# Three closing stages in one block, tile results stored by pairs, and a rotation ahead of gathers

## The chip, the cores and the metric

The kernel runs on one core of one Trainium2 chip. The metric is the device time of one execution in microseconds (us). Five engines run their own instruction streams and meet only at semaphores: TensorE (PE, matrix products and transposes), VectorE (DVE), ScalarE (ACT), GpSimd (POOL) and SyncE (SP). In this kernel SP issues all plain DMAs and POOL all indirect ones (gathers and scatters by a list of rows). Each engine works strictly in the order of its program, so what stands behind a waiting instruction waits too.

## What is computed

The input x has 8 sequences of 512 rows with 128 columns, float32. Six residual blocks follow each other, each on a layer norm of x:

```python
x = x + 0.5 * moe(layernorm(x))        # 8 experts, the best 2 for each row, SiLU gate, hidden 256
x = x + attention16(layernorm(x))      # 16 heads of width 8, rotary embedding, no mask
x = x + 0.5 * moe(layernorm(x))        # the same weights again
x = x + 0.5 * lowrank_ffn(layernorm(x))    # 128 -> 32 -> 512, gelu, 512 -> 32 -> 128
x = x + causal_attention(layernorm(x))     # one head of width 128
x = x + 0.5 * lowrank_ffn(layernorm(x))    # the same weights again
```

## The kernel before, in words

A unit is one sequence: 512 rows as four tiles of 128. Every stage runs over the 8 units, software-pipelined by hand: each engine has a function `iteration(t)` that does some steps of unit t and earlier steps of units t+1, t+2 and so on. `t.after(k)` is unit t+k, or nothing where there is none. `skewed` calls it from t = -lead to n + lag - 1, with the middle in a loop.

**Stage `sort`** (`sort_stage`, about 0 to 202 us) is the first expert block. `Sorter` picks two experts for each row, POOL scatters the rows to lists by expert in DRAM (`moe_a_sorted_x`), and 72 tiles of 128 rows (`TILES`) go through their expert. For each SP iteration n (sort_stage's `sync` block) SP issues `experts.load(n + 6)`, a read of 64 KB at an address that it first loads from a table (L2314, L2315), and `experts.store(n - 3)`, a write of 64 KB (L2321) once ACT has copied that tile's result out of PSUM (L2330). At n = 0, 8, ..., 56 it also issues two stores of split weights (L1927). There are 8 input buffers and 8 result buffers (`WAYS`). PE takes tile n+2's transpose (L2219) in its iteration n, so a load is used four PE iterations after the SP iteration that issues it.

**Stage `heads`** (`heads_stage`, about 202 to 890 us) combines those results, does the attention of 16 heads and the routing of the second expert block, and then runs the second set of 72 tiles. An iteration t has 64 steps k. DVE does `combine_first` for unit t+3 at steps 18 and 20 and `combine_second` at 22 and 23, `statistics` at 30 and 32, `normalise` at 36. `combine_first` (L2400) waits until all eight gathers of that unit have landed. PE makes the query and key products of unit t+2 (L1081, steps Q, QR, K, KR; for t = -1 these are 6, 9, 21, 24); DVE multiplies them by cosine (L1313) and sine (L1317); POOL adds the two (`rotated`, L973), ACT takes the rounded part (`hi`, L1274), POOL the rest (`lo`, L975). Each unit has two such rotations, n = 0 for the queries and n = 1 for the keys. ACT's `neg_max` of unit 0 (L1246) stands behind ACT's first `hi` of unit 1, and PE's key product of unit 1 waits for that `neg_max`. `norm.root` is POOL's reciprocal square root (L86, L89) from DVE's statistics; `normalise` (L98) waits for it.

POOL's order at t = -2 ends with the gathers of unit 2 (8 indirect DMAs, L2384). At t = -1 it is: 8 gathers of unit 3; both rotations of unit 1 (`rope`); `root` of unit 2. At t = 0: 8 gathers of unit 4, `root` of unit 3.

Scores (L1050, for ACT's exponential) and scores for the maximum (L1069, for DVE's L1306) share three PSUM buffers in turn, so PE, ACT and DVE proceed in lock step there.

**Stages `ffn_a`, `causal`, `ffn_b`** (`ffn_stage`, `causal_stage`, `ffn_stage`; about 890 to 1125 us) are the last three blocks, each with its own `nc.Block`. A block ends when all its engines are done, after its last store has landed, and the next one's loads start behind it. In an ffn stage the engines' orders in iteration t are:

- PE: `hid` of unit t (L307), `out` of t-1 (L314), `rank` of t+1 (L320), `low` of t (L327), the transposes of t+2 (L108)
- ACT: four gelus of t (L343), the rounded half of `rank` of t+1 (L351, `rank_hi`), `low` of t (L354), `xt` of t+2 (L357)
- DVE: in ffn_a first `combine` of t+2 (L2400, L2410); statistics of t+2 (L69, L79); `y` of t-1 (L373); `normalise` of t+2 (L98); in ffn_a `xb` of t+1 (L381); the rest half of `rank` of t+1 (L386, `rank_lo`)
- POOL: `root` of t+2; in ffn_b `xb` of t+1 (L294)

PE's `hid` of t+1 waits for `rank_lo`, and in program order it stands behind the transposes of t+2, which wait for `normalise` of t+2.

Of the kernel before, what the change touches and what calls it, by code (L numbers as in the profile page):

```python
# [4 lines left out]

# [11 lines left out]
P = 128  # L17
B, T, D = 8, 512, 128
NT = T // P
# [92 lines left out]

class Unit:
# [11 lines left out]


def skewed(engine, iteration, lead, lag=0, n=B, ways=2):

    first, last = max((lag + ways - 1) // ways, 1), (n - lead) // ways
    for t in range(-lead, ways * first):
        iteration(Unit(t // ways, t % ways, n, ways))
    with engine.Fori(first, last) as pair:
        for k in range(ways):
            iteration(Unit(pair, k, n, ways))
    for t in range(ways * last, n + lag):
        iteration(Unit(t // ways, t % ways, n, ways))

# [90 lines left out]
def ffn_stage(nc, name, src, dst, const, w, routed=None):  # L230

    with ExitStack() as ctx:
        sb = lambda n, s, d=F32: ctx.enter_context(nc.sbuf_tensor(f"{name}_{n}", s, d))
        ps = lambda n, s: ctx.enter_context(nc.psum_tensor(f"{name}_{n}", s, F32))
        sem = lambda n: ctx.enter_context(nc.semaphore(f"{name}_{n}"))
        xt_ps = ps("xt_ps", [P, T])
        norm = Combined(nc, ctx, name, src, const, xt_ps, *routed) if routed else \  # L240
            Norm(nc, ctx, name, src, const, xt_ps)
        xt = [sb(f"xt{k}", [P, T]) for k in range(2)]
        xb = [sb(f"xb{k}", [P, NT, D]) for k in range(2)]
        rank = [sb(f"rank{k}", [P, T], F32R) for k in range(2)]
        hid = [sb(f"hid{c}", [P, T]) for c in range(FC)]
        low = [sb(f"low{k}", [P, T]) for k in range(2)]
        y = [sb(f"y{k}", [P, NT, D]) for k in range(2)]
        rank_ps = ps("rank_ps", [P, T])
        hid_ps = [ps(f"hid_ps{c}", [P, T]) for c in range(FC)]
        low_ps = ps("low_ps", [P, T])  # L250
        out_ps = ps("out_ps", [P, NT, D])
        xt_copied, rank_done, rank_hi, rank_lo = [sem(n) for n in ("xt_copied", "rank_done", "rank_hi", "rank_lo")]
        hid_done, gelu_done, low_done, low_copied = [sem(n) for n in ("hid_done", "gelu_done", "low_done", "low_copied")]
        out_done = sem("out_done")
        xb_done = [sem(f"xb_done{k}") for k in range(2)]
        y_done = [sem(f"y_done{k}") for k in range(2)]
        y_stored = [sem(f"y_stored{k}") for k in range(2)]

        xb_loaded = [sem(f"xb_loaded{k}") for k in range(2)]
        bias = w["b2_half"][:].unsqueeze(1).to_broadcast([P, NT, D])  # L260
        src_v = src.rearrange("b (i p) d -> b p i d", p=P)
        dst_v = dst.rearrange("b (i p) d -> b p i d", p=P)

        with nc.Block() as block:
            @block.sync
            def _(sp):
                def iteration(t):
                    if at := t.after(3):
                        if routed:
                            norm.load(sp, at)  # L270
                            norm.fetch(sp, at)
                        else:
                            norm.load(sp, at, norm.xn_done)
                    if not routed and (at := t.after(1)):

                        sp.wait_ge(y_done[at.par], at.pair)
                        sp.dma_start(xb[at.par][:], src_v[at.u]).then_inc(xb_loaded[at.par], 16)
                    if at := t.after(-1):
                        sp.wait_ge(y_done[at.par], at.pair + 1)
                        sp.dma_start(dst_v[at.u], y[at.par][:]).then_inc(y_stored[at.par], 16)  # L280

                skewed(sp, iteration, lead=3, lag=1)

                for par in range(2):
                    sp.wait_ge(y_stored[par], 16 * (B // 2))

            @block.gpsimd
            def _(pool):
                def iteration(t):
                    if at := t.after(2):  # L290
                        norm.root(pool, at)
                    if not routed and (at := t.after(1)):
                        pool.wait_ge(xb_loaded[at.par], 16 * (at.pair + 1))
                        nc.gpsimd.tensor_tensor(xb[at.par][:], xb[at.par][:], bias, ALU.add).then_inc(  # L294
                            xb_done[at.par], 1)

                skewed(pool, iteration, lead=2)

            @block.tensor
            def _(pe):  # L300
                def iteration(t):
                    if at := t.after(0):

                        pe.wait_ge(rank_lo, at.u + 1)
# [25 lines left out]
                    if at := t.after(2):  # L330

                        norm.transpose(pe, at)

                skewed(pe, iteration, lead=2, lag=1)

            @block.scalar
# [2181 lines left out]
```

## Time and profile before

| what | value |
|---|---|
| median of 3 runs | 1122.41 us (1121.52 to 1136.16) |
| the profiled execution | 1127.11 us, of which 1125.3 us are the span of the profile |
| PE busy | 869.7 us (77%), 5072 instructions |
| DVE busy | 796.9 us (71%) |
| ACT busy | 581.4 us (52%) |
| POOL busy | 395.1 us (35%) |
| mean granted TensorE clock | 0.923 |

How to read it: shares of busy time are averages over stages with different limits, so they don't say what an edit is worth. In a row of a timeline the bracket gives how long the engine had been idle before the group, and whose work ended that idle time. A row with "x4" is four instructions in a run, and its second number is then the time from the first one's start to the last one's end. "SPq" is the sequencer of SyncE issuing DMAs. The granted clock is 1.00 at 2.4 GHz and 0.50 at 1.2 GHz.

### The profile page before, as it was taken

What the parts mean: (1) busy time and instruction counts of PE and PEld (TensorE: products, weight loads), DVE (VectorE), ACT (ScalarE), POOL (GpSimd) and SP (SyncE); (2) the same over time, 40 slices, a digit from 0 to 9 for tenths busy, and PEclk for the clock granted to TensorE, in tenths of its full rate; (3) what the DMA queues carried; (4) which work ended last, traced back from release to release, by engine and by line L of the source; (5) the groups of instructions that cost most, each with busy time, mean ns of one, the idle gap of its engine ahead of it and who ended that gap; (6) DMA issues with size and microseconds to landing.
All of it is one profiled execution on the core that took longest, in us unless ns stands there. A gap on an engine that the chain in (4) does not pass through costs nothing. (4 is left out here: it accounts for less than half of the span.)

```text
span 1125.3 us, 19013 instructions
## 1 busy us (share of the span) xinstructions
PE 869.7 (77%) x5072; PEld 489.2 (43%) x5072; DVE 796.9 (71%) x2174; ACT 581.4 (52%) x1138; POOL 395.1 (35%) x443
## 2 busy tenths in 40 slices
PE   3369999134889898988889988887899457599767
PEld 3257777111223333333333333336788333366534
DVE  5766654577888798888987787656766478277564
ACT  1236656501566566656666666664445245355456
POOL 2777200565323162524131230315765311111033
PEclk9999999566899899989999998989999868799979
DMA  8534333244414242433333240512332233111033
GB/s 252 122 106 159 113 111 99 80 112 110 111 48 122 60 122 60 116 85 87 86 80 84 50 113 2 189 42 63 93 88 82 85 122 93 57 48 47 28 116 109
DMA packets 128608, 105.54 MB, mean 94 GB/s; under 512 B 23296, under 2 KB 111872, under 8 KB 128256
## 3 DMA queue, kind: packets, MB, share of 16 engines
q1 hardware_dynamic: 120064, 86.94, 28.3%
q0 software_dynamic: 8448, 17.45, 4.8%
q8 instruction: 44, 0.72, 0.3%
q14 instruction: 52, 0.43, 0.1%
HBM read 58.55 MB, written 45.25 MB: 92 GB/s over the span
## 5 line engine op out<-in xcount | busy, mean ns | idle before, releaser
L1306 DVE TENSOR_REDUCE heads_row_max<-heads_ring_ps 128x2 f32<-128x1024 f32 x256 | 311.4, 1222 | 69.4 <-PE heads_ring_ps L1069 68.7
L1228 ACT ACTIVATE heads_prob<-heads_ring_ps 128x1024 f32<-128x1024 f32 x256 | 257.5, 1023 | 153.8 <-PE heads_ring_ps L1050 151.4
L1069 PE MATMUL heads_ring_ps<-heads_kx,heads_qx 64*128 64x512 f32 x512 | 114.6, 447 | 50.2 <-ACT heads_prob L1228 29.4
L1038 PE MATMUL heads_value_ps<-heads_prob,heads_vx 128*32 128x512 f32 x1024 | 144.6, 638 | 5.7 <-ACT heads_prob L1228 5.5
L1050 PE MATMUL heads_ring_ps<-heads_qx,heads_kx 64*128 64x512 f32 x512 | 127.9, 500 | 10.1 <-DVE heads_row_max L1306 10.1
L1050 PEld LDWEIGHTS heads_ring_ps<-heads_qx,heads_kx 64*128 64x128 f32 x512 | 49.8, 193 | 142.4 <-issue 88.9
L2384 POOL DMA_INDIRECT heads_result<-moe_a_sorted_y,moe_a_tables_back x64 | 62.0, 968 | 100.1 <-POOLq L2445 80.7
L1493 POOL DMA_INDIRECT moe_b_sorted_x<-route_xn,route_at_now x64 | 62.1, 970 | 95.0 <-DVE route_at_now L1631 77.2
L1069 PEld LDWEIGHTS heads_ring_ps<-heads_kx,heads_qx 64*128 64x128 f32 x512 | 51.4, 196 | 84.7 <-issue 42.7
L2184 POOL DMA_INDIRECT moe_b_sorted_y<-heads_before,moe_b_expert_place x72 | 69.2, 961 | 35.7 <-issue 23.9
L1870 POOL DMA_INDIRECT moe_a_sorted_x<-sort_xn,moe_a_tables_at x64 | 63.3, 990 | 28.6 <-issue 18.6
L2340 DVE TENSOR_TENSOR sort_tile_h<-sort_tile_silu,sort_up_ps 128x256 f32<-128x256 f32 x72 | 30.3, 421 | 47.8 <-ACT sort_tile_silu L2239 45.4
L2239 ACT ACTIVATE heads_x<-heads_ring_ps 128x256 f32<-128x256 f32 x72 | 27.7, 384 | 66.1 <-PE heads_ring_ps L2204 65.9
L973 POOL TENSOR_TENSOR heads_rotated<-heads_by_cos,heads_by_sin 128x512 f32<-128x512 f32 x16 | 20.5, 1283 | 117.5 <-DVE heads_by_sin L1317 117.3
L2227 PE MATMUL heads_ring_ps<-experts_down,heads_xn 128*128 x288 | 48.5, 291 | 9.3 <-DVE heads_before L2288 6.5
L2258 DVE TENSOR_TENSOR heads_x<-heads_x,heads_ring_ps 128x256 f32<-128x256 f32 x72 | 30.2, 419 | 27.7 <-ACT heads_x L2239 27.0
L2227 PE MATMUL sort_y_ps<-experts_down,sort_tile_ht 128*128 x288 | 47.0, 286 | 0.6 <-ACT sort_tile_y L2330 0.6
L2239 ACT ACTIVATE sort_tile_silu<-sort_up_ps 128x256 f32<-128x256 f32 x72 | 27.7, 384 | 35.2 <-PE sort_up_ps L2204 35.2
L2227 PEld LDWEIGHTS heads_ring_ps<-experts_down,heads_xn 128*128 128x128 f32 x288 | 38.1, 192 | 16.6 <-issue 15.6
L2227 PEld LDWEIGHTS sort_y_ps<-experts_down,sort_tile_ht 128*128 128x128 f32 x288 | 37.6, 190 | 4.6 <-issue 3.5
L2202 PE MATMUL sort_up_ps<-sort_hi,sort_tile_hi 128*128 x72 | 35.7, 495 | 2.8 <-DVE sort_tile_lo L2345 2.8
L1038 PEld LDWEIGHTS heads_value_ps<-heads_prob,heads_vx 128*32 128x32 f32 x1024 | 20.4, 109 | 39.7 <-issue 28.6
(349 smaller groups left out, 1831.6 us busy)
## 6 DMA issues: line engine op xcount, KB each, us to landing
heads_qx<-heads_spilled SPq DMA_DIRECT2D x128, 64.0 KB, 2.4
heads_kx<-heads_spilled SPq DMA_DIRECT2D x128, 64.0 KB, 2.4
heads_spilled<-heads_hi SPq DMA_DIRECT2D x48, 128.0 KB
heads_result<-moe_b_sorted_x SPq DMA_DIRECT2D x72, 66.0 KB, 1.9
sort_tile_x<-moe_a_sorted_x SPq DMA_DIRECT2D x72, 64.0 KB, 1.8
moe_a_sorted_y<-sort_tile_y SPq DMA_DIRECT2D x72, 64.0 KB, 1.7
heads_spilled<-heads_lo SPq DMA_DIRECT2D x32, 128.0 KB
ffn_a_result<-moe_b_sorted_y SPq DMA_DIRECT2D x8, 512.0 KB, 4.1
```

The costliest lines, as they stand in the source:

```text
L1038: last = nc.tensor.matmul(value_ps[32 * j:32 * j + 32, :], vx[at.par][:, c, 4 * g + j, :], prob[2 * (s % 2) + j // 2][:, j % 2, :], start= ...
L1050: last = nc.tensor.matmul(ring_ps[score_turn(at, n) % 3][:, low, :], rows(kx[at.par], head)[:, c * P:(c + 1) * P], rows(qx[at.par], head), ...
L1069: last = nc.tensor.matmul(ring_ps[max_turn(at, n) % 3][:, low, :], rows(qx[at.par], head)[:, tile * P:(tile + 1) * P], rows(kx[at.par], he ...
L1228: nc.scalar.activation(prob[n % 4][:], ring_ps[score_turn(now, n) % 3][:], ACT.Exp, scale=float(DH) ** -0.5).then_inc(exp_done, 1)
L1306: nc.vector.tensor_reduce(row_max[:, q, :, slot % 2, tile], ring_ps[max_turn(at, n) % 3][:], AX_X, ALU.max).then_inc(row_max_done, 1)
L1493: nc.gpsimd.indirect_dma_start(slots["x"], bass.IndirectOffsetOnAxis(ap=w["at_now"][par][:, i, j:j + 1], axis=0), w["xn"][par][:, i, :], N ...
L1870: self.nc.gpsimd.indirect_dma_start(self.slots["x"], bass.IndirectOffsetOnAxis(ap=self.r["at"][:, n, j:j + 1], axis=0), self.xn[n // NT][: ...
L2184: self.nc.gpsimd.indirect_dma_start(self.slots["y"], bass.IndirectOffsetOnAxis(ap=self.place[at.par][:, 0:1], axis=0), self.y[at.par], Non ...
L2202: nc.tensor.matmul(self.up_ps[k], self.hi[k], self.w["hi"][:, one, :], start=True, stop=False)
L2227: last = nc.tensor.matmul(self.y_ps, self.ht[at.par % 2][:, c, :], self.w["down"][:, bass.ds(expert * 2 + c, 1), :], start=(c == 0), stop= ...
L2239: nc.scalar.activation(self.silu[at.par % 2], self.up_ps[at.par % 2][:, 0:HID], ACT.Silu).then_inc(self.silu_done, 1)
L2384: self.nc.gpsimd.indirect_dma_start(self.result[at.par][:, i, j, :], None, self.slots["y"], bass.IndirectOffsetOnAxis(ap=self.r["back"][:, ...
```

## The change

1. **sort**: the eight result buffers become four of double size, `tile_y{k}` [128, 2, 128]. SP stores two tiles with one DMA of 128 KB (packets stay 512 B, the length of a row), at even n only, so 36 stores in place of 72. ACT's copy into a buffer waits for the store of the pair that last used it.
2. **heads**, POOL only: 4 of the 8 gathers of unit 2 stay at t = -2. At t = -1 the order is: rotation n = 0 of unit 1; the other 4 gathers of unit 2; rotation n = 1 of unit 1; the 8 gathers of unit 3; `root` of unit 2. No instruction is added or removed.
3. **ffn_a, causal, ffn_b** become `ffn_part`, `causal_part`, `ffn_part`, each a set of five functions, run by one `tail_stage` in one block. `in_turn` counts t through all three: the iteration of a part that ends and of the part that begins are called one after the other on each engine. `causal` begins with its iteration -2 behind ffn_a's iteration 6, and ffn_b with -2 behind causal's 6. The eight PSUM banks are shared. SP's loads of a later part wait for the stores of the same rows (`stored`), and the first write to the shared output bank waits for the last `y` of the part before (`last_out`).
4. **in both ffn parts**: on DVE `rank_lo` of t+1 moves ahead of `normalise` of t+2 (and of `xb`).
5. The block of the last stages has `no_gpsimd_drain=True`.

```diff
@@ ffn_part, vector(dve, t) @@
         if at := t.after(-1):
             ...
             nc.vector.tensor_tensor(y[at.par][:], out_ps, xb[at.par][:], ALU.add).then_inc(y_done[at.par], 1)
+        if at := t.after(1):
+            dve.wait_ge(rank_hi, at.u + 1)
+            nc.vector.tensor_tensor(rank[at.par][64:P, :], rank_ps[64:P, :],
+                                    rank[at.par][64:P, :].bitcast(F32), ALU.subtract).then_inc(rank_lo, 1)
         if at := t.after(2):
             norm.normalise(dve, at)
         if routed and (at := t.after(1)):
             ...                                    # xb
-        if at := t.after(1):
-            dve.wait_ge(rank_hi, at.u + 1)
-            nc.vector.tensor_tensor(rank ...).then_inc(rank_lo, 1)
@@ ffn_part and causal_part, sync(sp, t) @@
         if at := t.after(3):
+            sp.wait_ge(stored[at.par], 16 * (at.pair + 1))
             norm.load(sp, at, ...)
@@ the three parts in one block @@
+def in_turn(engine, iteration, lead):
+    away = Unit(-B, 0, B)
+    unit = lambda t: Unit(t // 2, t % 2, B)
+    t = -lead
+    for part in range(3):
+        while t < part * B + 2:
+            iteration(unit(t), unit(t - B), unit(t - 2 * B))
+            t += 1
+        units = [away, away, away]
+        with engine.Fori(1, (B - lead) // 2) as pair:
+            for k in range(2):
+                units[part] = Unit(pair, k, B)
+                iteration(*units)
+        t = part * B + (B - lead) // 2 * 2
+    while t < 3 * B + 1:
+        iteration(unit(t), unit(t - B), unit(t - 2 * B))
+        t += 1
+
+def tail_stage(nc, srcs, dst, const, w_ffn, w_causal, routed):
+    with ExitStack() as ctx:
+        banks = [ctx.enter_context(nc.psum_tensor(f"tail_bank{k}", [P, T], F32)) for k in range(8)]
+        a = ffn_part(nc, ctx, "ffn_a", srcs[0], srcs[1], const, w_ffn, banks, routed=routed)
+        c = causal_part(nc, ctx, "causal", srcs[1], srcs[2], const, w_causal, banks, a.y_stored, a.y_done)
+        b = ffn_part(nc, ctx, "ffn_b", srcs[2], dst, const, w_ffn, banks, c.y_stored, c.y_done)
+        with nc.Block(no_gpsimd_drain=True) as block:
+            ...                                    # on each engine: a's step of t, then c's of t-8, then b's of t-16
@@ heads_stage, gpsimd, iteration(t) @@
-                    if (at := t.after(4)) and at.u != 2:
+                    if (at := t.after(4)) and at.u not in (2, 3):
                         norm.gather(pool, at, (0, 1) if at.u == 1 else (0, 1, 2, 3))
                     ...
-                    if (at := t.after(2)) and at.u < 2:
+                    if (at := t.after(2)) and at.u == 0:
                         rope(at)
+                    if at and at.u == 1:
+                        rope(at, (0,))
+                        norm.gather(pool, t.after(3), (2, 3))
+                        rope(at, (1,))
+                        norm.gather(pool, t.after(4), (0, 1, 2, 3))
                     if at := t.after(3):
                         norm.root(pool, at)
                     ...                            # t = -2, after the two memsets:
-                        norm.gather(pool, t.after(4), (0, 1, 2, 3))
+                        norm.gather(pool, t.after(4), (0, 1))
@@ sort_stage, sync @@
-                    if n >= 3:
+                    if n >= 3 and n % 2 == 0:
                         experts.store(sp, n - 3)
@@ Gathered.store @@
-        sp.dma_start(self.slots["y"][n * P:(n + 1) * P, :], self.y[at.par]).then_inc(self.y_stored[at.par], 16)
+        rows = self.slots["y"][(n - 1) * P:(n + 1) * P, :].rearrange("(k p) d -> p k d", p=P)
+        sp.dma_start(rows, self.both_y[at.par // 2][:]).then_inc(self.y_stored[at.par // 2], 16)
@@ macaron_kernel @@
-        ffn_stage(nc, "ffn_a", between[1], between[2], const, w_ffn, (r_b, slots_b))
-        causal_stage(nc, "causal", between[2], between[3], const, w_causal)
-        ffn_stage(nc, "ffn_b", between[3], out, const, w_ffn)
+        tail_stage(nc, between[1:4], out, const, w_ffn, w_causal, (r_b, slots_b))
```

## Rows read from the trace of the kernel before

**Rows 1.** Timeline of SP's queue in the sort stage: start us, us, engine, line.

```profile
54.01 6.31 SPq L2315 DMA_DIRECT2D sort_tile_x<-moe_a_sorted_x  x6
...
173.38 0.34 SPq L2315 DMA_DIRECT2D sort_tile_x<-moe_a_sorted_x  x1
...
176.17 0.34 SPq L2315 DMA_DIRECT2D sort_tile_x<-moe_a_sorted_x  x1
...
177.74 0.34 SPq L2315 DMA_DIRECT2D sort_tile_x<-moe_a_sorted_x  x1
```

**Rows 2.** Tile query, PE's last product per tile, two windows; one wait (us, times).

```profile
L2204 PE MATMUL sort_up_ps<-sort_lo,sort_tile_hi x22: 389/397/401, 75.7 to 108.9; 128*128 x22
...
L2204 PE MATMUL sort_up_ps<-sort_lo,sort_tile_hi x49: 389/396/405, 108.9 to 195.5; 128*128 x49
...
PE sort_tile_xt_ps L2219 <- DMA sort_tile_x<-moe_a_sorted_x: 5.8, 9, 1.1
```

**Rows 3.** Timeline of PE, one tile to the next, late in sort.

```profile
191.24 0.39 PE L2204 MATMUL sort_up_ps<-sort_lo,sort_tile_hi 128*128 x1
...
192.71 0.39 PE L2204 MATMUL sort_up_ps<-sort_lo,sort_tile_hi 128*128 x1
```

**Rows 4.** Timeline of POOL at the start of heads, with idle time and releaser.

```profile
264.36 0.95 POOL L2384 DMA_INDIRECT heads_result<-moe_a_sorted_y,moe_a_tables_back  x1 [0.30 <-issue]
...
277.16 1.27 POOL L975 TENSOR_TENSOR heads_lo<-heads_rotated,heads_hi 128x512 fp32r<-128x512 f32 x1 [0.73 <-ACT heads_hi L1274]
279.62 0.20 POOL L86 TENSOR_TENSOR heads_var<-heads_mv,eps 128x4 f32<-128x4 f32 x1 [1.19 <-DVE heads_mv L79]
```

**Rows 5.** Timeline of DVE in the same stretch.

```profile
255.22 0.69 DVE L1317 TENSOR_TENSOR heads_by_sin<-heads_misc_ps,heads_sin 128x512 f32<-128x512 f32 x1
...
260.35 0.61 DVE L2400 SCALAR_TENSOR_TENSOR heads_before<-heads_result,moe_a_tables_gate,heads_before 128x128 f32<-128x128 f32 x2
...
269.68 0.69 DVE L1313 TENSOR_TENSOR heads_by_cos<-heads_misc_ps,heads_cos 128x512 f32<-128x512 f32 x1 [5.92 <-PE heads_misc_ps L1081]
...
280.97 1.26 DVE L98 TENSOR_SCALAR heads_xn<-heads_x,heads_mv,heads_rstd 128x128 f32<-128x128 f32 x4 [1.43 <-POOL heads_rstd L89]
```

**Rows 6.** Timeline of PE, the score that waits for DVE's maximum.

```profile
283.28 0.79 PE L1050 MATMUL heads_ring_ps<-heads_qx,heads_kx 64*128 64x512 f32 x2 [2.43 <-DVE heads_row_max L1306]
```

**Rows 7.** Timelines of DVE, PE and ACT inside ffn_a.

```profile
947.04 1.11 DVE L98 TENSOR_SCALAR ffn_a_xn<-ffn_a_x,ffn_a_mv,ffn_a_rstd 128x128 f32<-128x128 f32 x4 [0.68 <-POOL ffn_a_rstd L89]
...
926.30 2.07 PE L307 MATMUL ffn_a_hid_ps<-ffn_a_rank,ffn_v_stack 128*128 128x512 f32 x4 [0.65 <-DVE ffn_a_rank L386]
...
931.82 0.59 ACT L351 CAST ffn_a_rank<-ffn_a_rank_ps 128x512 fp32r<-128x512 f32 x1 [2.27 <-PE ffn_a_rank_ps L320]
```

**Rows 8.** Timelines of PE and ACT inside ffn_b.

```profile
1080.20 2.07 PE L307 MATMUL ffn_b_hid_ps<-ffn_b_rank,ffn_v_stack 128*128 128x512 f32 x4 [0.33 <-DVE ffn_b_rank L386]
...
1101.03 1.21 PE L307 MATMUL ffn_b_hid_ps<-ffn_b_rank,ffn_v_stack 128*128 128x512 f32 x4
...
1105.71 0.66 PE L108 MATMUL ffn_b_xt_ps<-ident,ffn_b_xn 128*128 128x128 f32 x4 [0.60 <-DVE ffn_b_xn L98]
...
1104.02 0.59 ACT L351 CAST ffn_b_rank<-ffn_b_rank_ps 128x512 fp32r<-128x512 f32 x1
```

**Rows 9.** Timelines of DVE, PE and ACT at the two stage changes.

```profile
961.95 0.69 DVE L386 TENSOR_TENSOR ffn_a_rank<-ffn_a_rank_ps,ffn_a_rank 64x512 fp32r<-64x512 f32 x1
...
974.73 0.87 DVE L69 BATCH_NORM_STATS2 causal_stats<-causal_x 128x6 f32<-128x128 f32 x4 [5.36 <-DMA causal_x<-between]
...
978.70 1.11 PE L108 MATMUL causal_xt_ps<-ident,causal_xn 128*128 128x128 f32 x4 [10.06 <-DVE causal_xn L98]
...
989.25 0.37 ACT L566 ACTIVATE causal_prob<-causal_score_ps,causal_neg_max 128x128 f32<-128x128 f32 x1
...
1055.57 1.13 DVE L641 SCALAR_TENSOR_TENSOR causal_y<-causal_out_ps,causal_inv_sum,causal_res 128x128 f32<-128x128 f32 x4 [2.42 <-PE causal_out_ps L510]
...
1064.39 1.13 DVE L641 SCALAR_TENSOR_TENSOR causal_y<-causal_out_ps,causal_inv_sum,causal_res 128x128 f32<-128x128 f32 x4 [2.43 <-PE causal_out_ps L510]
```

More of the change, by code:

```diff
@@ L124, in after @@
         return Unit(pair, par, self.n, self.ways)
[L127 to L138, printed above, removed]
 def unrolled(iteration, lead, lag=0, n=B, ways=2):
@@ new lines, in causal_part, with sync, gpsimd @@
+    y_done = [sem(f"y_done{k}") for k in range(2)]
+    y_stored = [sem(f"y_stored{k}") for k in range(2)]
+    dst_v = dst.rearrange("b (i p) d -> b p i d", p=P)
+    def sync(sp, t):
+        if at := t.after(3):
+            sp.wait_ge(stored[at.par], 16 * (at.pair + 1))
+            norm.load(sp, at, res_copied)
+        if at := t.after(0):
+            sp.wait_ge(y_done[at.par], at.pair + 1)
+            sp.dma_start(dst_v[at.u], y[at.par][:]).then_inc(y_stored[at.par], 16)
+    def gpsimd(pool, t):
+        if at := t.after(2):
+            norm.root(pool, at)
+            pool.wait_ge(norm.xn_done[at.par], at.pair + 1)
+            pool.wait_ge(y_done[at.par], at.pair)
+            pool.sem_inc(copying, 1)
+            nc.gpsimd.tensor_copy(res[at.par][:], norm.x[at.par][:]).then_inc(res_copied[at.par], 1)
@@ new lines, in score, with prob_transpose @@
+    def score(pe, at, i):
+        pe.wait_ge(exp_done, at.u * NT + max(i - 1, 0))
+        n = (i + 1) * P
+        nc.tensor.matmul(score_ps[i % 2][:, 0:n], q[at.par][:, i * P:n], k_[at.par][:, 0:n],
+                         start=True, stop=True).then_inc(score_done, 1)
+    def prob_transpose(pe, at, i):
+        pe.wait_ge(exp_done, at.u * NT + i + 1)
+        pe.wait_ge(prob_t_copied, at.u * NT + max(i - 1, 0))
+        for j in range(i + 1):
+            last = nc.tensor.transpose(prob_t_ps[i % 2][:, j, :], prob[i][:, j * P:(j + 1) * P],
+                                       const["ident"][:])
+        last.then_inc(prob_t_done, 1)
@@ new lines, in scalar @@
+    def scalar(act, t):
+        now, nxt = t.after(0), t.after(1)
+        if now:
+            exponential(act, now, 0)
+            exponential(act, now, 1)
+        if nxt:
+            act.wait_ge(q_done, nxt.u + 1)
+            nc.scalar.activation(q[nxt.par][:], qv_ps[:], ACT.Identity, bias=w["bq"][:, 0:1],
+                                 scale=SCALE).then_inc(q_copied, 1)
+        if now:
+            exponential(act, now, 2)
+            copy_prob_t(act, now, 0)
+            copy_prob_t(act, now, 1)
+            exponential(act, now, 3)
+            for i in (2, 3):
+                copy_prob_t(act, now, i)
+        if ahead := t.after(2):
+            act.wait_ge(norm.xt_done[ahead.par], ahead.pair + 1)
+            nc.scalar.copy(xt[ahead.par][:], xt_ps[:]).then_inc(xt_copied, 1)
@@ L967, in _, with rope @@
             def _(pool):
-                def rope(at):
-                    for n in range(2):
+                def rope(at, which=(0, 1)):
+                    for n in which:
                         pool.wait_ge(sin_done, at.u * 2 + n + 1)
```

592 lines of the change are left out of this document (278 added, 314 removed).

## The prediction, made before the changed kernel was run

> **What bounds the kernel now.** The page's busy shares name no bound (PE 77%, DVE 71%), so I read three stretches that the change touches, each in the timelines engine by engine, looking for who waits last.
>
> First SP's queue in the sort stage. From tile to tile SP's loads are 1.57 us apart where it also issues a store, 2.79 us where the two weight stores stand between (1.22 us more), while six loads without a store took 6.31 us, that is (6.31 - 0.34) / 5 = 1.19 us each [rows 1]. So a store costs the queue 0.38 us. PE's tiles are (108.9 - 75.7) / 21 = 1.58 us apart at first and (195.5 - 108.9) / 48 = 1.80 us later, and nine times, 5.8 us in all, its transpose is seen waiting for the load [rows 2]. Undisturbed, a tile takes PE 192.71 - 191.24 = 1.47 us [rows 3]. SP's own work with a weight store every eighth tile is 1.57 + 1.22 / 8 = 1.72 us, near the 1.80: from 109 us on SP's queue paces the stage, not PE.
>
> Second the start of heads, in POOL, DVE and PE. Sixteen gathers, 0.95 + 0.30 us each, end at 265.3; the second rotation of unit 1 ends at 278.43, and `root` of unit 2 starts at 279.62, released by DVE's statistics [rows 4]. DVE's first sine product of unit 1 was done at 255.9, its `combine_first` of unit 2 ran at 260.35, then it sat idle 5.92 us until 269.68, and its `normalise` of unit 2 waited for `root` until 280.97 [rows 5]. Directly after that PE's next score waits for DVE's maximum, 2.43 us [rows 6]: here DVE is on the path.
>
> Third the last stages. In ffn_a DVE is idle only the 0.68 us before `normalise` [rows 7]. In ffn_b four units from `hid` to `hid` take 1101.03 - 1080.20 = 20.83 us, 5.21 us each [rows 8]. At the two stage changes DVE and PE stand idle 5.4 and 10.1 us [rows 9].
>
> **Pair stores.** Per eight tiles SP now spends 8 x 1.19 + 4 x 0.38 + 1.22 = 12.3 us, 1.53 us a tile, and the same unexplained 0.08 as before (1.80 against 1.72) makes 1.61, until the weight stores end with tile iteration 56. SP starts some four PE iterations ahead, 5.9 us less a transfer of about 2, a lead that it used up by 109 us and now keeps. Last, nine tiles run at PE's 1.47. From tile 23 to 71 that is 39 x 1.61 - 3.7 + 9 x 1.47 = 72.3 us in place of 86.6: -14.3. A store of double size on the same queue may hold a load back, and DVE's list work in these iterations costs PE something that SP's pace now hides, so I take -13. Bounds: PE goes on at its first pace of 1.58, 48 x 1.58 = 75.8, which is -10.8, and the load-only spacing doesn't return in the steady loop, -5, or nothing at all (a rival). The waits for result buffers cost nothing: a pair is stored three iterations after its last tile and its buffer is written again at least five tiles, over 7 us, after that.
>
> **The rotation and the gathers.** The first rotation of unit 1 can't start before 255.9, when its sine product exists [rows 5]. POOL has done its four gathers by 250.4 (the sixteen started 16 x 1.25 = 20 us before 265.3) and idles. Rotation: 1.27 for the sum, 0.73 for ACT's `hi`, 1.27 for the rest [rows 4]: 255.9 to 259.2. This frees ACT's `neg_max` and with it PE's key product, which waited until 267.6; that is what the idle 5.92 us were. But the other four gathers of unit 2 now end at 259.3 + 5.0 = 264.3 and have landed near 266.0, and DVE's `combine_first`, which ran at 260.35 and stands ahead of the cosine product in DVE's order, waits for them. From 260.35 to the end of the maxima behind it DVE had 3.4 us of work before it went idle (269.68 - 5.92 = 263.76). So the cosine product comes at 266.0 + 3.4 = 269.4 in place of 269.68: -0.3. One wait takes the place of the other.
>
> Then the second rotation ends at 278.1. The eight gathers of unit 3, which were over at 265.3, start now and end at 278.3 + 8 x 1.25 = 288.3, and `root` of unit 2 stands behind them: 288.3 in place of 279.6. Behind it waits DVE's `normalise`, behind this the maxima, behind these PE's scores and ACT's exponentials [rows 6]. POOL, idle for 5.5 us and again for 10.5 us at the two rotations, has pushed 10 us of gathers in front of the path. Price: 288.3 - 279.6 = +8.7, the 0.3 taken off already. The three engines then go on in lock step, so nothing later takes it back. Bounds: 0 if PE and ACT make it up later, +10.
>
> **`rank_lo` ahead of `normalise`.** In ffn_a it fills DVE's 0.68 us [rows 7] wherever ACT's `rank_hi` is early enough. It isn't in units at the low clock: there ACT's copy starts 931.82 - 926.30 = 5.5 us after `hid` [rows 7], against 3.0 us at the high one [rows 8]. Four of seven units gain: -2.6 (0 to -4.5).
>
> In ffn_b the step costs. `hid` of t+1 stands on PE behind the transposes of t+2. A unit becomes one ring: `hid` to `rank_hi` done 2.99 + 0.59 = 3.6 [rows 8], `rank_lo` 0.7 [rows 9], `normalise` 1.15 [rows 7], transposes 0.7 [rows 8], hops included 6.25 us against 5.21. Before, `rank_lo` and the transposes ran beside each other. Five units by 1.04 and 2.0 for the first, whose gelu table load lies in the ring too: +7.2. Bounds: 0 to +8.
>
> **One block.** From ffn_a to causal: DVE's last `rank_lo` of ffn_a ends at 962.6 [rows 9], `xb` 0.7 later. The row of causal's unit 0 has long been loaded; from statistics to the transposes took 978.70 - 974.73 = 4.0 [rows 9], so they come at 967.4 in place of 978.7. But PE's `hid` of unit 7 stands behind them and is inserted into causal's ramp: 2.07 at the low clock [rows 7] and about 1.0 for `low`. Transposes to the first exponential were 989.25 - 978.70 = 10.55: 967.4 + 10.55 + 3.1 = 981.0, against 989.25: -8 (-5 to -11).
>
> From causal to ffn_b: the statistics of ffn_b start when `y` of unit 6 ends, 1056.7, its transposes at 1060.7, 1.1 us long, and only then come the scores of causal's unit 7, 5.5 us later than before. Its `y` ends at 1065.5 + 5.5 = 1071.0 [rows 9]. Then the statistics of unit 1 (1.4), `rank_lo` and `normalise` (1.9) and the transposes (0.8): `hid` of unit 0 at 1076.4 in place of 1080.2 [rows 8]: -3.8 (0 to -6). Loads are ready, since SP issues each behind a `y` store of the unit before.
>
> Last stages: -2.6 - 8 - 3.8 + 7.2 = -7.2. The missing drain is worth nothing; the last store sets the end.
>
> **Sum.** -13 + 8.7 - 7.2 = -11.5. The profiled execution took 1127.1 us, so its like would take 1115.6; it lies 4.7 us above the median 1122.4, and against the median I predict 1110.9, rounded to 1111.
>
> **Rivals.** *A: the late `root` costs nothing*, because the lock step has slack for it, or DVE's wait is met by DMA waits further on. Against it: DVE takes up the maxima 0 us after `normalise`, and PE waits for it. Time 1111 - 9 = 1102.
>
> *B: on the other side: PE paces the sort tiles, not SP.* Place: the transpose of each tile. For it: SP's 1.72 isn't quite 1.80, and only 5.8 us of waits are seen. Then the pair stores bring 0 and the sum is +1.5: 1124. It decides if the load spacing with half the stores stays above 1.75.
>
> *C: TensorE's clock drops in ffn_b.* PE has more idle time in a unit of 6.25 us than in one of 5.21. In ffn_a, with still more, every other unit ran `hid` in 2.07 and not 1.21 us [rows 7, 8]. A slow unit adds 5.5 - 3.0 = 2.5 to the ring; three of them +7.5: 1118. The Trainium skill, "TensorE: Matmul & The Clock Gate", section "HAM oscillation — how this bites in real kernels", says that idle gaps between short bursts of products throttle the array again each time; by this rule C is what happens. The rows of ffn_a bear it out, those of ffn_b at 5.21 us do not.
>
> *D: the change doesn't lengthen ffn_b's unit*, if the transposes are not what `hid` waits for: 1111 - 7 = 1104.
>
> **Chances.** Forecast 0.47 (own range 1106 to 1116), A 0.15, B 0.1, C 0.13, D 0.1, A with D 0.05 (1095). Cases under 1100 and over 1124 hold about 0.1 each, so the range is 1099 to 1124. Two per cent, 22 us, is about what a measurement of this kernel can tell from no change. Faster by over 2% (under 1100) needs A with D, or A with a larger gain in sort: 0.1. Slower by over 2% (over 1145) needs B with something unseen: 0.02.
>
> **What would show it.** Right: sort's last product at 181 to 184 us in place of 195.5; SP's loads 1.2 to 1.6 us apart. POOL's `root` of unit 2 behind eight gathers, DVE idle some 8 us ahead of that `normalise`, and `combine_first` of unit 2 behind a wait for a DMA. ffn_b's `hid` 6.2 us apart, DVE waiting for ACT's `rank`. No idle of 10 us on PE at the stage changes, but about 5. Wrong: a sort stage as long as before; a first score after `normalise` that comes no later, counted from the first gather; ffn_b still at 5.2 us a unit.

## The result, and the profile after

The changed kernel takes 1121.5 us (median of 20 runs, 1110.7 to 1127.1) beside 1128.2 us for the kernel before, run on the same chip (20 runs, 1120.4 to 1136.2): ratio 0.9935, 95% interval 0.9913 to 0.9957, so 7.3 us less, 4.9 to 9.8 by the interval. The prediction was 1111 with a range of 1099 to 1124, and held a change of less than 2% for the likeliest. The forecast gain was too large: -11.5 us against a measured -7.3. The base was off too: the three runs shown ahead had a median of 1122.4, all twenty have 1128.2. Against that base 1111 is 17.2 us less, and less than half of it came. Here and in the experiments, runs more than 1.5% above a kernel's fastest are left out of its time and ratio: one of twelve in only_pairs and in only_heads, three of six in old_heads.

The profiled execution of the changed kernel took 1110.7 us (span 1108.8), the fastest of its twenty. So its span is not compared with that of before as a whole. It is cut at four instructions that both kernels have, and the cuts are set against those of thirteen more executions.

First the sort stage: SP's queue, and the tile query for PE's last product (two windows; ns min/median/max, first and last start). They answer to [rows 1] and [rows 2].

```profile
174.52 1.43 SPq L2353 DMA_DIRECT2D sort_tile_x<-moe_a_sorted_x  x2
175.99 0.43 SPq L2360 DMA_DIRECT2D moe_a_sorted_y<-sort_tile_y  x1
177.18 0.33 SPq L2353 DMA_DIRECT2D sort_tile_x<-moe_a_sorted_x  x1
...
L2242 PE MATMUL sort_up_ps<-sort_lo,sort_tile_hi x22: 388/397/618, 75.7 to 108.3; 128*128 x22
...
L2242 PE MATMUL sort_up_ps<-sort_lo,sort_tile_hi x48: 390/394/403, 109.8 to 185.6; 128*128 x48
```

Two loads and one store take SP 177.18 - 174.52 = 2.66 us, 1.33 a tile. The last product starts at 185.6 in place of 195.5, not at 181 to 184. What PE and SP wait for in this stage (us in total, times, longest):

```profile
PE sort_ht_ps L2252 <- DVE sort_tile_h L2379: 4.7, 7, 1.1
...
SPq L2360 <- ACT sort_tile_y L2369: 17.7, 16, 2.8
```

and, of the kernel before:

```profile
PE sort_ht_ps L2214 <- DVE sort_tile_h L2340: 0.7, 2, 0.5
```

PE waits for no load any more (5.8 us before, [rows 2]). It waits for DVE, 4.7 us in place of 0.7, and SP waits for ACT's results. The timelines of DVE and PE show one such gap:

```profile
123.19 0.68 DVE L1888 TENSOR_TENSOR sort_reached<-sort_spot,sort_tiles_since 128x512 f32<-128x512 f32 x1
123.90 0.69 DVE L1889 TENSOR_TENSOR sort_reached<-sort_reached,sort_tiles_shift 128x512 f32<-128x512 f32 x1
124.63 0.69 DVE L1890 TENSOR_TENSOR sort_moved<-sort_reached,sort_tiles_shift 128x512 f32<-128x512 f32 x1
125.36 0.42 DVE L2379 TENSOR_TENSOR sort_tile_h<-sort_tile_silu,sort_up_ps 128x256 f32<-128x256 f32 x1
...
124.63 0.40 PE L2242 MATMUL sort_up_ps<-sort_lo,sort_tile_hi 128*128 x1
125.83 0.44 PE L2252 MATMUL sort_ht_ps<-ident,sort_tile_h 128*128 128x128 f32 x2 [0.80 <-DVE sort_tile_h L2379]
...
127.20 0.39 PE L2242 MATMUL sort_up_ps<-sort_lo,sort_tile_hi 128*128 x1
```

Three operations on the back tables (where each row's result lies) stand together ahead of `sort_tile_h`, and PE's tile takes 127.20 - 124.63 = 2.57 us instead of 1.47 ([rows 3]).

The start of heads in POOL, DVE and PE, which answers to [rows 4], [rows 5] and [rows 6]:

```profile
193.32 1.07 POOL L2423 DMA_INDIRECT heads_result<-moe_a_sorted_y,moe_a_tables_back  x1 [70.42 <-POOLq L2484]
...
266.90 1.27 POOL L1006 TENSOR_TENSOR heads_lo<-heads_rotated,heads_hi 128x512 fp32r<-128x512 f32 x1 [0.73 <-ACT heads_hi L1310]
268.32 0.96 POOL L2423 DMA_INDIRECT heads_result<-moe_a_sorted_y,moe_a_tables_back  x1
...
277.07 0.94 POOL L2423 DMA_INDIRECT heads_result<-moe_a_sorted_y,moe_a_tables_back  x1 [0.30 <-issue]
278.04 0.21 POOL L88 TENSOR_TENSOR heads_var<-heads_mv,eps 128x4 f32<-128x4 f32 x1
```

```profile
256.11 0.61 DVE L2439 SCALAR_TENSOR_TENSOR heads_before<-heads_result,moe_a_tables_gate,heads_before 128x128 f32<-128x128 f32 x2 [5.32 <-DMA heads_result<-moe_a_sorted_y,moe_a_tables_back]
...
268.91 0.37 DVE L81 BATCH_NORM_AGGREGATE heads_mv<-heads_stats 128x2 f32<-128x6 f32 x4
279.40 1.26 DVE L100 TENSOR_SCALAR heads_xn<-heads_x,heads_mv,heads_rstd 128x128 f32<-128x128 f32 x4 [10.12 <-POOL heads_rstd L91]
...
281.70 0.79 PE L1086 MATMUL heads_ring_ps<-heads_qx,heads_kx 64*128 64x512 f32 x2 [11.12 <-DVE heads_row_max L1342]
```

DVE has the statistics of unit 2 ready at 269.3, but POOL comes to `root` at 278.04, behind eight gathers. PE's next score waits 11.12 us where it waited 2.43.

The last stages, in DVE's timeline: two units of ffn_a with the change to causal, and two of ffn_b. They answer to [rows 7], [rows 9] and [rows 8].

```profile
937.50 0.69 DVE L350 TENSOR_TENSOR ffn_a_rank<-tail_bank,ffn_a_rank 64x512 fp32r<-64x512 f32 x1 [0.70 <-ACT ffn_a_rank L327]
938.23 1.11 DVE L100 TENSOR_SCALAR ffn_a_xn<-ffn_a_x,ffn_a_mv,ffn_a_rstd 128x128 f32<-128x128 f32 x4
...
944.55 0.69 DVE L350 TENSOR_TENSOR ffn_a_rank<-tail_bank,ffn_a_rank 64x512 fp32r<-64x512 f32 x1
...
953.37 0.86 DVE L71 BATCH_NORM_STATS2 causal_stats<-causal_x 128x6 f32<-128x128 f32 x4
...
968.89 0.69 DVE L345 TENSOR_TENSOR ffn_a_y<-tail_bank,ffn_a_xb 128x512 f32<-128x512 f32 x1 [1.64 <-PE tail_bank L294]
969.50 0.29 DVE L553 TENSOR_TENSOR tail_bank<-tail_bank,causal_mask 128x128 f32<-128x128 f32 x1
969.82 0.29 DVE L556 TENSOR_REDUCE causal_neg_max<-tail_bank 128x1 f32<-128x128 f32 x1
...
1062.47 0.69 DVE L350 TENSOR_TENSOR ffn_b_rank<-tail_bank,ffn_b_rank 64x512 fp32r<-64x512 f32 x1 [4.41 <-ACT ffn_b_rank L327]
1066.88 0.69 DVE L345 TENSOR_TENSOR ffn_b_y<-tail_bank,ffn_b_xb 128x512 f32<-128x512 f32 x1 [1.27 <-PE tail_bank L294]
1068.48 0.69 DVE L350 TENSOR_TENSOR ffn_b_rank<-tail_bank,ffn_b_rank 64x512 fp32r<-64x512 f32 x1 [0.91 <-ACT ffn_b_rank L327]
...
1072.99 0.69 DVE L345 TENSOR_TENSOR ffn_b_y<-tail_bank,ffn_b_xb 128x512 f32<-128x512 f32 x1 [1.36 <-PE tail_bank L294]
```

Causal's statistics start in the middle of ffn_a, at 953.4, and its first mask and row maximum (`causal_neg_max`, 969.82) come straight behind ffn_a's last `y`. In ffn_b a unit takes 1072.99 - 1066.88 = 6.1 us (five of them 30.05, so 6.01), and DVE waits for ACT's rank copy ahead of everything else.

### The profile page after: what moved, and what is told of

It is laid out like the page before. It is cut to its first block and busy times, and to the rows that moved or that the text cites. A ratio compares the mean times of both kernels' runs of the same rounds, so it can differ in the third digit from the quotient of the medians.

```text
span 1108.8 us, 18970 instructions
## 1 busy us (share of the span) xinstructions
PE 849.4 (77%) x5072; PEld 485.9 (44%) x5072; DVE 794.4 (72%) x2174; ACT 578.1 (52%) x1138; POOL 394.5 (36%) x443
## 5 line engine op out<-in xcount | busy, mean ns | idle before, releaser
L1074 PE MATMUL heads_value_ps<-heads_prob,heads_vx 128*32 128x512 f32 x1024 | 141.5, 625 | 6.1 <-ACT heads_prob L1264 5.9
L1529 POOL DMA_INDIRECT moe_b_sorted_x<-route_xn,route_at_now x64 | 62.0, 968 | 94.9 <-DVE route_at_now L1667 77.1
```

The lines of the kernel that those rows point to most:

```text
L1074: last = nc.tensor.matmul(value_ps[32 * j:32 * j + 32, :], vx[at.par][:, c, 4 * g + j, :], prob[2 * (s % 2) + j // 2][:, j % 2, :], start= ...
L1529: nc.gpsimd.indirect_dma_start(slots["x"], bass.IndirectOffsetOnAxis(ap=w["at_now"][par][:, i, j:j + 1], axis=0), w["xn"][par][:, i, :], N ...
```

## The experiments

Twelve kernels in three groups; the kernels of a group ran on one chip beside the kernel before (17 or 23 runs of it per group, medians 1129.4 to 1130.7). A time is the median. The ratio compares the kernel with the runs of the kernel before in its own group; it is not the quotient of the two medians (for combo_old this would be 0.9735), and what is said of times goes by the ratio. Differences in us are the ratio's distance from 1, times 1128.2. Besides its time each kernel gives one profile, cut at the same instructions: POOL's first gather of heads, the second operation of `root` (L89 or L91) for unit 2, for unit 3 and for the first unit of ffn_a, and the end. All in us:

```
kernel        time    ratio [95%]             1st     gather to  root u2   root u3    tail
                                              gather  root u2    to u3     to ffn_a
before       1128.2   1                       203.0    76.9      28.4      593.0     224.0
changed      1121.5   0.9935 [0.9913,0.9957]  193.3    85.0      29.9      585.9     214.7
only_pairs   1120.9   0.9941 [0.9907,0.9976]  193.0    76.6      29.9      588.0     223.5
only_heads   1138.9   1.0090 [1.0056,1.0123]  202.1    85.8      28.2      585.9     225.2
only_tail    1121.1   0.9940 [0.9905,0.9974]  204.2    76.8      28.1      593.1     216.3
rank_only    1135.1   1.0030 [0.9997,1.0062]  202.5    77.4      28.1      603.6     229.4
old_heads    1101.7   0.9789 [0.9723,0.9856]  191.5    77.4      28.1      589.4     213.3
root_first   1110.1   0.9849 [0.9803,0.9896]  191.1    76.5      28.4      598.2     216.0
rank_b_back  1112.8   0.9875 [0.9822,0.9928]  193.4    85.3      29.9      598.3     208.9
split_late   1121.7   0.9937 [0.9901,0.9973]  192.0    86.5      28.4      597.6     216.0
spread       1112.6   0.9867 [0.9806,0.9927]  189.2    86.4      28.4      592.8     213.8
combo        1106.6   0.9807 [0.9753,0.9862]  193.2    76.7      28.4      598.4     209.4
combo_old    1100.4   0.9789 [0.9742,0.9837]  192.6    77.4      28.2      585.5     208.0
best         1099.6   0.9738 [0.9687,0.9789]  189.7    77.2      28.4      589.2     209.0
```

The cuts repeat within 1 to 3 us wherever the edit doesn't touch them, except one: the stretch in the middle, which no edit touches, runs from 585.5 to 603.6 (last section). The steps are therefore settled by the cuts, and the times say whether the sum arrives. Only best is faster by more than 2% with its whole interval.

**Each part alone.**

only_pairs: the kernel before with

```diff
-                    if n >= 3:
+                    if n >= 3 and n % 2 == 0:
                         experts.store(sp, n - 3)
```

and the paired buffers.

> The kernel before with the pair stores of the sort stage alone. Theory by steps: the profile of the changed kernel has its first gather of heads at 193.3 us in place of 203.0, and in the old order of POOL nothing takes this back, so root of unit 2 comes at 270.2 in place of 279.9 and the time is 9.7 us shorter than before (about 1118.5 against 1128.2). Rival (the start of heads doesn't follow the sort stage, since the gathers then wait for the last results to land or something else sets unit 2's start): the first gather is 9.7 us earlier, unit 2's root is not, and the time is that of before within 2 us.

First gather at 193.0, `root` of unit 2 at 269.60 as expected. Up to that point nothing takes the gain back in the old order. From there to `root` of unit 3 this profile takes 29.9 us in place of 28.4, at a granted clock of 0.78 in place of 0.86 (windows view from one `root` to the next), so 1.5 us were lost here. That comes neither from the stores nor from the order: old_heads has both and took 28.1 at 0.88. Time -6.7 us (-2.7 to -10.5), which holds the 9.7 expected and leaves out the rival's "within 2 us".

only_heads: the kernel before with

```diff
-                    if (at := t.after(2)) and at.u < 2:
+                    if at and at.u == 1:
+                        rope(at, (0,))
+                        norm.gather(pool, t.after(3), (2, 3))
+                        rope(at, (1,))
+                        norm.gather(pool, t.after(4), (0, 1, 2, 3))
                         ...                        # and four gathers fewer at t = -2
```

> The kernel before with the new order of POOL at the start of heads and nothing else. Theory by steps: from POOL's first gather to root of unit 2 it takes 85 us, as in the changed kernel, in place of 76.9, and from there the same or up to 1.5 us more to root of unit 3; the time is 8 to 10 us longer than before, ratio 1.007 to 1.009. Rival (the new order was made for the shorter sort stage and costs less without it, since the results have landed long before): within 3 us of before.

The theory by steps held: 85.8 us from gather to `root`, and the kernel is slower by 10.2 us (6.3 to 13.9).

```profile
286.63 0.94 POOL L2389 DMA_INDIRECT heads_result<-moe_a_sorted_y,moe_a_tables_back  x1 [0.30 <-issue]
287.58 0.22 POOL L86 TENSOR_TENSOR heads_var<-heads_mv,eps 128x4 f32<-128x4 f32 x1
```

These rows of POOL's timeline, beside the 279.62 of [rows 4], show the cost: no idle time in front of `root`, gathers up to it.

only_tail: the kernel before with `tail_stage` (the one block, rank halves forward).

> The kernel before with the last three stages in one block and the rank halves moved forward, and nothing else. Theory by steps: from the first root of ffn_a to the end the changed kernel's profile takes 214.7 us in place of 224.0, so the time is 9.4 us shorter (about 1119). Rival (a part of these 9.4 us is the granted clock of that one execution, 0.94 against 0.92): the time is 3 to 6 us shorter, and the same stretch in this kernel's profile takes 218 to 221 us.

Tail 216.3, time -6.8 us (-2.9 to -10.7). The six kernels with the changed tail as it is have 213.3 to 216.3, mean 215.0; the three with the old tail 223.5 to 225.2, mean 224.2. So -9.2 by the cuts: the theory by steps, with only a little of the first profile's 9.4 due to its good clock. The time alone holds both the 9.4 and the rival's 3 to 6.

**The start of heads repaired in two ways.** root_first: the changed kernel with

```diff
                         rope(at, (1,))
+                        norm.root(pool, t.after(3))
                         norm.gather(pool, t.after(4), (0, 1, 2, 3))
```

(and no second `root` of that unit).

> The changed kernel with one line moved: POOL computes root of unit 2 ahead of the eight gathers of unit 3, not behind them. Theory by steps: DVE's mean and variance of unit 2 are ready at 269.3 us, so root is at 269.5 in place of 278.0 and the normalise behind it at 270.7 in place of 279.4; the eight gathers end 2 us later, at 280, long before DVE combines unit 3 at about 287. The time is 8.5 us shorter than the changed kernel's. Rival (something else holds PE until 280 anyway, the gathers of unit 3 among them): within 2 us of the changed kernel.

`root` of unit 2 comes 76.5 us after the first gather in place of 85.0, and POOL idles ahead of it again:

```profile
267.35 0.20 POOL L88 TENSOR_TENSOR heads_var<-heads_mv,eps 128x4 f32<-128x4 f32 x1 [1.19 <-DVE heads_mv L81]
...
268.86 1.07 POOL L2424 DMA_INDIRECT heads_result<-moe_a_sorted_y,moe_a_tables_back  x1 [0.19 <-issue]
```

One line gives back 8.5 us, and by the ratios the time is 9.7 us shorter than the changed kernel's. The gathers behind it delay nothing: `root` of unit 3 follows after 28.4 us as before.

old_heads: the changed kernel with the old order of POOL, the diff of only_heads undone.

> The changed kernel with POOL's old order at the start of heads (16 gathers ahead of both rotations of unit 1, root of unit 2 right behind them). Theory by steps: root of unit 2 comes at 270.2 us (that of before, 279.9, less the 9.7 of the sort stage) in place of 278.3, and the time is 8 us shorter than the changed kernel's. Rival (the new order costs nothing; the late root only looks late): the same time as the changed kernel within 2 us.

77.4 us from gather to `root`, 7.6 less than the changed kernel. Its ratio, 0.9789, rests on three of six runs and says little of the size; the three left out took 1118 us. The new order with `root` in time (76.5 and 76.7) is some 0.5 us shorter than the old one's mean of 77.1, as small as the -0.3 forecast for the first rotation.

**The ring in ffn_b.** rank_b_back: the changed kernel with

```diff
+        if not routed and (at := t.after(2)):
+            norm.normalise(dve, at)
         if at := t.after(1):
             dve.wait_ge(rank_hi, at.u + 1)
             ...
-        if at := t.after(2):
+        if routed and (at := t.after(2)):
             norm.normalise(dve, at)
```

> The changed kernel with the rank halves of ffn_b, and of ffn_b alone, behind normalise again as in the kernel before. Theory by steps: the forward place makes a ring in ffn_b (y, rank, normalise, transpose, copy, product), the changed kernel's y results are 6.01 us apart in steady state against 5.13 before; with the old place they are 5.1 to 5.3 apart again, and from the first root of ffn_a to the end it takes 4.5 to 5 us less (210 in place of 214.7). Rival (the distance of 6 us comes from the shared PSUM banks of the one block, not from the place of the rank halves): 6.0 us apart still, the same time.

```profile
1088.86 0.69 DVE L345 TENSOR_TENSOR ffn_b_y<-tail_bank,ffn_b_xb 128x512 f32<-128x512 f32 x1 [0.83 <-PE tail_bank L294]
1089.65 1.11 DVE L100 TENSOR_SCALAR ffn_b_xn<-ffn_b_x,ffn_b_mv,ffn_b_rstd 128x128 f32<-128x128 f32 x4
1090.80 0.69 DVE L352 TENSOR_TENSOR ffn_b_rank<-tail_bank,ffn_b_rank 64x512 fp32r<-64x512 f32 x1
...
1093.78 0.69 DVE L345 TENSOR_TENSOR ffn_b_y<-tail_bank,ffn_b_xb 128x512 f32<-128x512 f32 x1 [0.85 <-PE tail_bank L294]
```

In this timeline `normalise` runs while ACT still copies, and `rank` waits for nothing. The units are 5.13 us apart again (five of them 25.64) and the tail is 208.9, not 210; by the ratios the time is 6.8 us less than the changed kernel's: the forward place cost 215.0 - 208.8 (mean of the four kernels without it) = 6.2 us. The shared banks cost nothing in this distance.

rank_only: the kernel before, in three stages, with the rank halves ahead of `normalise` in both feed-forward stages.

> The kernel before with the rank halves ahead of normalise in both feed-forward stages, three separate stages as before. Theory by steps: ffn_a's normalises come 7.2 us apart in place of 7.7 (2.7 us less in the stage), ffn_b's y results 6.0 apart in place of 5.1 (4.4 to 5.4 more), so from the first root of ffn_a to the end 225.5 to 226.5 us against 223.5 to 224.0, and the block alone is worth 10 to 11 us of the changed kernel's tail. Rival (the lengthening in ffn_b came with the one block): ffn_b keeps 5.1 and the stretch is 2.7 us shorter.

Time +3.4 us (-0.3 to 7.0). Units of ffn_b 6.01 us apart without the one block, so the ring is the order's doing. The tail is 229.4, above the 225.5 to 226.5 expected: from the last causal `y` to the last `y` of ffn_b it takes 65.7 us in place of 57.5, +8.3, while ffn_a gains some 3. By this one profile the block alone is worth 229.4 - 215.0 = 14 us, more than the 10 to 11 I expected.

**What paces the sort tiles.** split_late: the changed kernel with

```diff
-                    if n >= 0 and n % 8 == 0 and n // 8 < E:
+                    if 0 <= n - (TILES - E) < E:
```

for the sixteen weight stores.

> The changed kernel with the sixteen weight stores of the sort stage's queue moved behind its last load, where SP has nothing else to do. Theory that SP's queue still paces the sort tiles (what the prediction assumed): 14 of them, 0.43 us each and 0.36 of a load's overhead per pair, leave the queue between tile 0 and 56, and the first gather of heads comes 4 to 6 us earlier, near 188. Theory that the engines pace now (PE's 1.47 us a tile plus the gaps in which DVE makes the lists): PE waited for no load in the changed kernel, so the first gather stays within 1.5 us of the 191.1 to 193.3 us seen in the kernels with pair stores, and PE's gaps of 2.4 to 2.8 us behind DVE's list work are all still there.

First gather at 192.0, inside the 191.1 to 193.4 of the other kernels with pair stores, time as the changed kernel's. PE still waits seven times for DVE:

```profile
PE sort_ht_ps L2252 <- DVE sort_tile_h L2379: 4.0, 7, 0.8
```

So SP's queue doesn't pace any more. spread: split_late with

```diff
-                    if n in BACK:
-                        sorter.results(dve, tiles, BACK.index(n))
+                    for k, first in enumerate(BACK):
+                        if 1 <= k <= 4 and first <= n < first + 3:
+                            sorter.results(dve, tiles, k, n - first)
+                        elif n == first and not 1 <= k <= 4:
+                            sorter.results(dve, tiles, k)
```

> The kernel with the late weight stores, and besides in DVE's loop of the sort stage the three 0.69 us operations of four of the back tables' parts given to three consecutive tiles, one each, not to one tile together. Theory that the engines pace the sort tiles: a tile beside three such operations took PE 2.5 us in place of 1.47, beside one it has 0.71 + 0.69 = 1.40 us of DVE's work, which hides; four gaps of about 1 us go and POOL's first gather is at 188 us in place of 192.0. Theory that SP's queue or the loads pace: the gather stays at 191 to 192 us.

```profile
PE sort_ht_ps L2258 <- DVE sort_tile_h L2385: 1.7, 3, 0.9
```

Four of the seven waits go, and the first gather comes at 189.2, 2.8 us earlier, not 4. So DVE's list work in whole parts does pace PE; a part of its relief is lost elsewhere, which I did not follow.

**Together.** combo: the changed kernel with rank_b_back's edit, `root` of unit 2 in time and four gathers of unit 3 ahead of the second rotation.

> The changed kernel with both repairs: ffn_b's rank halves behind normalise, and in POOL's queue root of unit 2 ahead of the last gathers of unit 3, with the first four gathers of unit 3 ahead of the second rotation, where POOL is idle for 10.4 us. Theory by steps: 8.9 us from the root and 4.5 us from ffn_b, so about 13 us less than the changed kernel and 20 less than before, ratio near 0.982. Rival (the two gains are not additive, since a heads stage that starts earlier is stretched by a lower granted clock later): 6 to 9 us less than the changed kernel.

combo_old: rank_b_back with POOL's old order.

> The changed kernel with the old order of POOL at the start of heads and ffn_b's rank halves behind normalise, so the kernel before with pair stores, one block, and rank halves forward in ffn_a alone. Theory by steps: -11 us from the sort stage, -8.7 from the tail, another -4.5 from ffn_b, 24 in all against before, ratio near 0.979, and within 1 us of the kernel with both repairs. Rival (the new order of gathers has a use of its own once root is early): 1 to 3 us slower than that one.

best: combo_old with the edits of split_late and spread.

> Pair stores, one block, rank halves forward in ffn_a alone, POOL's old order at the start of heads, late weight stores and the spread back tables: all that the runs so far show as a gain. By steps: sort stage -15 us (first gather at 188 in place of 203.6), heads 0, tail -8.7 and -4.5: 28 us less than before, ratio near 0.975. Rival (below the present time a lower granted clock in the middle gives part of it back): ratio 0.979 or higher, no better than without the last two edits.

The gains add. combo has 76.7 us to `root` and a tail of 209.4; combo_old 77.4 and 208.0. Their ratios, 0.9807 and 0.9789, are near the 0.982 and 0.979 expected, their intervals overlap and the cuts that the edits touch differ by 1 us, so neither order of gathers is shown to be better. best, at 0.9738 (0.9687 to 0.9789), beats the kernel before and the changed kernel: 29.6 us less than before, 28 expected. Whether it beats combo_old is not shown by the times, since the intervals overlap; by the cuts its first gather comes 2.9 us earlier (189.7 against 192.6).

## Where the prediction was right, and where it was wrong

- **Base.** The sum was set against 1122.4, the median of three runs. Twenty gave 1128.2. Of the 10.5 us between 1111 and 1121.5 this is 5.8, and no step of the argument.
- **Pair stores, -13: too large; this is the term that was mis-sized.** Seven kernels with pair stores alone in this stage have their first gather at 191.1 to 193.4, mean 192.6; four without at 202.1 to 204.2, mean 203.0: -10.4. The step that failed is that SP's queue, at 1.61 us a tile, goes on pacing PE, and that DVE's list work and held-back loads together add only 1.3 us to it. SP was free by then, and PE waited for no load. From 108.3 to 185.6 us PE took 77.3 us for 48 tiles, where the sum had 72.3 + 1.3 = 73.6. At its own 1.47 us a tile they are 70.6; beside DVE's list work a tile took 2.5, and 4.7 us of such waits are seen, 0.6 for ACT. The remaining 1.4 us are not traced. That the mean comes out at 1.61 as well is a coincidence. The bound of -10.8 from PE's first pace, 1.58, came nearest, in part by luck, since PE's later pace is 1.47 with gaps. Rival B in its own form (no gain at all) fell, but its mechanism, PE and not SP as the pace, is what the stage came to once the stores were paired.
- **Heads, +8.7 - 0.3: right.** Gather to `root` of unit 2 takes 85.0 to 86.5 us in the five kernels with the new order unrepaired, mean 85.8, and 76.6 to 77.4 in the seven with the old, mean 77.1: +8.7. DVE's wait for the late gathers took the first rotation's place (5.32 us behind a DMA in the changed kernel). Rival A fell: only_heads is slower by 10.2 us, and root_first is faster than the changed kernel.
- **Rank halves, -2.6 in ffn_a and +7.2 in ffn_b: right in kind.** The last seven roots of ffn_a are 7.7 us apart on average before and 7.2 to 7.4 in the profiles with the changed order, so some 2.5 us over six distances. The ring is 6.01 us, not 6.25, and costs 6.2 us in one block, 8.3 in three. Five units by 0.88 are 4.4 us of it, where the sum had 5.2; the rest, 1.8 and 3.9, stands against its 2.0 for the first unit. Rival D fell. So did C: from the first `y` of ffn_b to the last the granted clock was 1.00, the higher of the two levels, in all seven kernels with this order. In the changed kernel PE was busy there for only 27.31 of 37 us and idle for 1.3 us in each unit ahead of the transposes (a row of the windows view, and one of PE's timeline). The section of the Trainium skill cited ahead ("TensorE: Matmul & The Clock Gate", section "HAM oscillation — how this bites in real kernels") tells of a kernel in which short bursts of products are each followed by a longer wait for a DMA and start again at the lower level. The prediction carried that over to the shorter idle stretches of ffn_b; these did not bring the lower level.

```profile
1063.00:1100.00 37.00, 27.31 (x163) 15.61 (x160) 20.95 (x77) 24.63 (x44) 12.38 (x15) 1.00 0.37 107
...
1070.38 0.66 PE L110 MATMUL tail_bank<-ident,ffn_b_xn 128*128 128x128 f32 x4 [1.29 <-DVE ffn_b_xn L100]
```

- **One block, -8 and -3.8: right, the second a little small.** In the profile of the changed kernel the first row maximum of causal comes 75.7 us after the first `root` of ffn_a in place of 86.6, -10.9 against -10.6 forecast (-2.6 and -8). From there to the last `y` it takes 135.4 us in place of 134.0, +1.5; with 6.2 for the ring the second change gave -4.7, with the 8.3 of rank_only it would be -6.8. The sum behind the -3.8 has a slip: the work it names after 1071.0 (1.4, 1.9 and 0.8) ends at 1075.1, not at 1076.4, which would have been -5.1. The tail as a whole gave -9.2, not -7.2: about 1 from the ring, 1 from here.
- **The sum.** By the cuts -10.4 + 8.7 - 9.2 = -10.9, close to the -11.5, since the two wrong sizes cancel. So its nearness is partly luck. The times say -7.3, at most -9.8. The times of the three parts alone (-6.7, +10.2, -6.8) add to -3.3, each with about 4 us either way. Whether the difference of 1 to 4 us between cuts and times lies in the middle stretch, where one profile can't measure it, stays open.

## What to carry to other kernels

When a queue stops being the bound, the next pace is not its new period but what the engines did all along: bound the gain by the engines' own pace including the work that the queue's slowness used to hide. On an in-order queue an operation that others wait for (here a 1.3 us `root`) goes ahead of work needed a unit later; one line's place was worth 8.5 us, nearly as much as either of the two large edits (10.4 and 9.2). An order that pays in one stage can make a ring in its twin, so try it in each by itself.

## What the runs showed of the hardware

The middle stretch, untouched, differed by up to 18 us between the profiles of the kernels, and it goes with its granted clock: from 310 to 885 us this was 0.96 to 0.98 in the nine profiles with 585.5 to 593.1 us, 0.95 in the four with 597.6 to 598.4, and 0.94 in the one with 603.6. Whole runs of one kernel differ by about as much: the changed kernel's twenty lie between a span of 1108.8 us at a mean granted clock of 0.936 and 1125.0 at 0.910, about 6 us for each 0.01. The stretch differs unit by unit. These are POOL's `root` of three neighbouring units in the kernel before, and the windows between them, with one of the 2 us windows (columns: length, busy time of PE, PE's loads, DVE, ACT and POOL, granted clock, DMA share, GB/s):

```profile
546.83 1.04 POOL L89 TENSOR_TENSOR heads_y_norm_rstd<-heads_y_norm_var,minus_half 128x4 f32<-128x4 f32 x1
605.41 1.04 POOL L89 TENSOR_TENSOR heads_y_norm_rstd<-heads_y_norm_var,minus_half 128x4 f32<-128x4 f32 x1
666.49 1.05 POOL L89 TENSOR_TENSOR heads_y_norm_rstd<-heads_y_norm_var,minus_half 128x4 f32<-128x4 f32 x1
...
546.00:605.00 59.00, 52.14 (x334) 20.83 (x334) 50.81 (x99) 38.01 (x50) 16.64 (x17) 1.00 0.34 87
605.00:667.00 62.00, 55.01 (x332) 21.39 (x328) 49.54 (x84) 38.66 (x50) 16.11 (x17) 0.94 0.30 74
615.00:617.00 2.00, 2.00 (x14) 0.83 (x6) 0.19 (x1) 0.21 (x1) 0.00 (x0) 0.50 0.00 0
```

A unit takes 58.6 us at clock 1.00 and 61.1 at 0.94, with PE 88% busy in both windows; 0.94 is a mean: in windows of 2 us the clock is 0.50, the lower of the two levels, from 615 to 621 us and 1.00 for most of the rest, with PE busy for 2.00, 1.73 and 2.00 us of these three windows and for 1.35 and 1.93 us of the two before them. What brought the clock down there is not shown. Which units are hit changed from profile to profile. One look at a kernel like this can be wrong by more than this whole change is worth, in either direction.
